# Attention layer of a graph network: source numbers in a load of their own, and six idle products a pair on TensorE

### What does this kernel compute?

```python
h = (x @ W).reshape(num_nodes, heads, C)
a_src = jnp.sum(h * att_src, axis=-1)
a_dst = jnp.sum(h * att_dst, axis=-1)
e = a_src[src] + a_dst[dst]
e = jnp.where(e > 0, e, NEG_SLOPE * e)
m = jax.ops.segment_max(e, dst, num_segments=num_nodes)
ex = jnp.exp(e - m[dst])
den = jax.ops.segment_sum(ex, dst, num_segments=num_nodes)
alpha = ex / den[dst]
msg = h[src] * alpha[:, :, None]
out = jnp.zeros((num_nodes, heads, C), h.dtype).at[dst].add(msg)
return jnp.mean(out, axis=1) + b
```

### What was edited?

The array `meta` is loaded in two parts into two tiles. The source numbers (`mg`) are loaded in the pair's own turn as soon as the gathers of the pair four before have landed, and the gathers wait for this load alone. The target numbers (`meta`, columns 4 to 8; the last four columns are no longer loaded) and `ad` are loaded two turns later. On TensorE `t6` begins with six bf16 products of 512 columns into a tile that `t6` then overwrites.

```diff
+        mg = sbt(ph, "mgt", [128, 4, 2, 4], I32)
+        meta = sbt(ph, "metat", [128, 4, 2, 4], I32)
...
+            def load_src(j):
+                k = j.slot(4)
+                c = keep(e, regs, j, e.value_load(tb[0:1, ds(j.at() * 2, 1)], min_val=0, max_val=NCH - 2))
+                if not j.first(4):
+                    wait_sync(e, l_g[k], 128 * j.uses(4, -1), s_sync)
+                e.dma_start(mg[:, k, :, :], d["meta"][ds(c, 2), :, 0:4].rearrange("a p s -> p a s")).then_inc(l_mg[k], 16)
...
-                e.dma_start(meta[:, k, :, :], d["meta"][ds(c, 2), :, :].rearrange("a p s -> p a s")).then_inc(l_mt[k], 16)
+                e.dma_start(meta[:, k, :, :], d["meta"][ds(c, 2), :, 4:8].rearrange("a p s -> p a s")).then_inc(l_mt[k], 16)
...
-            pipeline(e, T, U, D, [(0, load)])
+            pipeline(e, T, U, D, [(0, load_src), (2, load)])
...
-                wait(e, l_mt[k], 48 * j.uses(4))
+                wait(e, l_mg[k], 16 * j.uses(4))
...
-                                             bass.IndirectOffsetOnAxis(ap=meta[:, k, h, s:s + 1], axis=0)).then_inc(l_g[k], 16)
+                                             bass.IndirectOffsetOnAxis(ap=mg[:, k, h, s:s + 1], axis=0)).then_inc(l_g[k], 16)
...
+                for _ in range(6):
+                    e.matmul(FR[q][:, 0:512], onesb[:, :], onesb[:, 0:1].to_broadcast([128, 512]), start=True, stop=True)
                 e.transpose(FR[q][:, 0:128], US[:, q, :], ident[:, :])
```

More of the change, by code:

```diff
@@ L1758, in phase_gat @@
     ident, ones, TAB, ADT = v["ident"], v["ones"], v["TAB"], v["ADT"]
+    onesb = v["onesb"]
     with ExitStack() as ph:
-        meta = sbt(ph, "metat", [128, 4, 2, 12], I32)
+        mg = sbt(ph, "mgt", [128, 4, 2, 4], I32)
+        meta = sbt(ph, "metat", [128, 4, 2, 4], I32)
         G = sbt(ph, "Gt", [128, 4, 4, 2, 130])
@@ L1781, in phase_gat @@
         FR = [pst(ph, f"FR{k}", [128, 512]) for k in range(2)]
+        l_mg = [sem(f"g_mg{k}") for k in range(4)]
         l_mt = [sem(f"g_mt{k}") for k in range(4)]
@@ L1819, in _ @@
             T = load_pairs(e, tb)
+            regs = [e.alloc_register(f"g_chunk{k}") for k in range(4)]
+            def load_src(j):
[4 more added lines that the diff above has]
+                e.dma_start(mg[:, k, :, :], d["meta"][ds(c, 2), :, 0:4].rearrange("a p s -> p a s")).then_inc(l_mg[k], 16)
             def load(j):
                 k = j.slot(4)
-                c = e.value_load(tb[0:1, ds(j.at() * 2, 1)], min_val=0, max_val=NCH - 2)
+                c = e.snap(regs[k], min_val=0, max_val=NCH - 2)
                 bases = base(e, j, 0), base(e, j, 1)
@@ L1867, in outside @@
                 e.tensor_tensor(neq[:, q, :, :, :], iob[:, q:q + 1, :, :].to_broadcast([128, 4, 2, W]),
-                                meta[:, k, :, 4:8].rearrange("p a s -> p s a").unsqueeze(3).to_broadcast([128, 4, 2, W]),
+                                meta[:, k, :, :].rearrange("p a s -> p s a").unsqueeze(3).to_broadcast([128, 4, 2, W]),
                                 ALU.not_equal).then_inc(s_nq, 1)
```

### What did one profiled run look like?

How to read it: one execution, slowest core, us unless ns; L and a number is a source line. 1 busy time by engine, 2 the same in 40 slices (tenths; PEclk the granted TensorE clock), 3 DMA queues, 4 the chain that set the end, 5 groups by cost and what they waited for, 6 DMA issues and landing times. The chain is left out here.

```text
span 5608.1 us, 126358 instructions
## 1 busy us (share of the span) xinstructions
PE 4272.4 (76%) x30418; PEld 3188.6 (57%) x30418; DVE 3881.8 (69%) x11000; ACT 2691.2 (48%) x6742; POOL 3717.3 (66%) x3867
## 2 busy tenths in 40 slices
PE   4999999999999997779999974666666666666663
PEld 4666666666666664457777743444444444444443
DVE  5888888888888886756666664555555555555557
ACT  3666666666666663167777742222222222222226
POOL 3777777777777772056666615777777777777772
PEclk7999999999999998878888875555555555555555
DMA  7555555555555553311111112222222222222231
GB/s 186 147 147 148 148 145 148 148 148 148 148 146 150 146 147 93 99 48 46 47 46 45 45 25 48 54 55 54 54 54 54 54 54 54 54 54 54 54 52 50
DMA packets 511007, 504.19 MB, mean 90 GB/s; under 512 B 308247, under 2 KB 370272, under 8 KB 510623
## 3 DMA queue, kind: packets, MB, share of 16 engines
q0 software_dynamic: 122832, 255.14, 19.2%
q1 hardware_dynamic: 317254, 130.23, 10.5%
q10 hardware_dynamic: 70794, 117.58, 6.3%
HBM read 476.88 MB, written 25.63 MB: 90 GB/s over the span
## 5 line engine op out<-in xcount | busy, mean ns | idle before, releaser
L1846 POOL DMA_INDIRECT Gt<-TAB,metat x1632 | 1565.9, 960 | 617.0 <-issue 497.0
L605 POOL DMA_INDIRECT G<-Atab,ms x1616 | 1545.2, 956 | 517.4 <-issue 483.3
L1305 POOL DMA_INDIRECT Gc<-XS,metac x560 | 539.1, 963 | 339.0 <-issue 189.2
L1978 PE MATMUL MT<-ident,M 128*128 128x128 f32 x816 | 227.4, 434 | 686.7 <-DVE M L1876 686.7
L1941 ACT ACTIVATE TE<-MT,ad 128x512 f32<-128x512 f32 x204 | 140.2, 687 | 926.5 <-DVE lt L1885 926.5
L742 PE MATMUL Z<-WB,ZR 96*128 96x128 f32 x3232 | 451.0, 283 | 161.9 <-DVE EE L628 125.5
L680 ACT ACTIVATE EE<-EE 128x512 f32<-128x512 f32 x404 | 254.8, 631 | 616.0 <-DVE EE L628 608.0
L1978 PEld LDWEIGHTS MT<-ident,M 128*128 128x128 f32 x816 | 145.8, 217 | 704.8 <-DVE M L1876 704.8
L742 PEld LDWEIGHTS Z<-WB,ZR 96*128 96x128 f32 x3232 | 394.9, 193 | 212.4 <-issue 106.3
L647 DVE TENSOR_TENSOR_SCAN ST<-mm,ST,ET 128x512 f32<-128x512 bf16 x404 | 514.5, 1273 | 0.7 <-issue 0.7
L649 DVE TENSOR_TENSOR_SCAN ST<-mm,ST,ET 128x512 f32<-128x512 bf16 x404 | 506.6, 1254 | 0.0
(11 more groups left out here) (290 smaller groups left out, 9046.4 us busy)
## 6 DMA issues: line engine op xcount, KB each, us to landing
mm<-MM ACTq DMA_DIRECT2D x202, 512.0 KB
ZR<-in_eft SPq DMA_DIRECT2D x202, 256.0 KB
Gt<-TAB,metat POOLq DMA_INDIRECT x1632
tb<-DF SPq DMA_DIRECT2D x202, 128.0 KB
G<-Atab,ms POOLq DMA_INDIRECT x1616
dq<-DQ SPq DMA_DIRECT2D x12, 768.0 KB, 5.9
Gc<-XS,metac POOLq DMA_INDIRECT x560, 2.5
ad<-ADT SPq DMA_DIRECT2D x408, 0.2 KB
```

What stands on the lines that cost most here:

```text
L605: e.indirect_dma_start(G[:, k, s, :], None, Atab, bass.IndirectOffsetOnAxis(ap=ms[:, k, s:s + 1], axis=0)).then_inc(l_g[k], 16)
L1305: e.indirect_dma_start(G[:, k, s, :], None, XS, bass.IndirectOffsetOnAxis(ap=meta[:, k, s:s + 1], axis=0)).then_inc(l_g[k], 16)
L1846: e.indirect_dma_start(G[:, k, s, h, :], None, TAB, bass.IndirectOffsetOnAxis(ap=meta[:, k, h, s:s + 1], axis=0)).then_inc(l_g[k], 16)
```

### What were the times without the change?

| what | value |
|---|---|
| time, median of 3 runs | 5588.8 us (5588.45 to 5597.23) |
| time of the profiled execution | 5609.97 us |
| its span | 5608.1 us |
| mean granted TensorE clock | 0.763 |
| busy: TensorE, VectorE, ScalarE, GpSimd | 76%, 69%, 48%, 66% |
| gathers of the attention layer (L1846, GpSimd) | 1632 of 960 ns |
| first and last of them start at | 3399.0 us and about 5463 us |

### Faster or slower?

New time over old: 1.0064, so slower.

The change made the kernel slower: 5622.99 us (median of 10 runs, 5618.36 to 5634.52) against 5588.62 us of the kernel before, run beside it (10 runs, 5577.72 to 5599.74). The ratio is 1.0064, with a 95% interval of 1.0053 to 1.0074, so 34.4 us by the medians.

A forecast was written before the change was run, and what follows sets the result against it. GpSimd's gathers were taken as the limit: 204 pairs of 10.1 us, some 2,060 us, unchanged by loads or products. No gain or loss was added, so 5588 us was predicted, range 5575 to 5640.

The forecast's parts named there:

- GpSimd sets the pace of the attention layer: Attention layer: GpSimd's gathers, 958 ns each with 0.30 us gaps, fill the middle; a pair takes 10.1 us.
- the new loads are worth nothing: Gathers' index loads: earlier source numbers remove no GpSimd wait, except 1 to 2 us possibly before the first gather.
- The price of the six products on TensorE: TensorE, each pair: six products cost 2.8 us at half clock, 1.0 us over the slack; 1.4 at full clock.
- they raise the clock at least part of the time: TensorE in the attention layer: some 85% busy at half clock with the products, so the clock rises from 0.50.
- The way named for a slower time: Attention layer: clock stays 0.50, TensorE and VectorE loop exceeds eight gathers, about 5,790 us; slower had chance 0.20.
- the gathers' number, size and price stay: GpSimd in the attention layer: the change leaves the gathers as they were, 958 ns each, eight a pair.
- the slack of VectorE: VectorE's wait for gathered rows, 1.79 us a pair, was taken to hold six full-clock products of 1.4 us.

### Why was the prediction wrong?

The forecast was no change, 5588 us, in a range of 5575 to 5640; it came out 34.4 us slower, which is inside the range but is the outcome that had been given a chance of 0.20. That the range held it was luck, as no step of the forecast gave a loss of this kind.

- That GpSimd sets the pace of the attention layer was right. Before and after, its gathers and the 0.30 us between them fill the middle of the layer, and VectorE waits for gathered rows, 1.79 us a pair of chunks before and 1.21 after.
- That the new loads are worth nothing was right. With them alone the kernel took 5590.5 us, a ratio of 1.0001 (0.9991 to 1.0011).
- The price of the six products on TensorE was right: they took 2.77 us where the clock stayed at half, against 2.8 forecast. That they raise the clock at least part of the time was right too: in the middle of the layer it had a mean of 0.75 after and 0.50 before, with TensorE 66% busy where some 85% had been put down for the clock at half. The way named for a slower time, a clock that stays at 0.50 and a loop of TensorE and VectorE longer than eight gathers (5,790 us), did not happen, and no run shows what it would have cost.
- The step that failed is the sentence that the gathers' number, size and price stay. The price rose: 1,632 gathers took 1592.2 us instead of 1565.9, and 165 of them were over 1000 ns instead of 43. I took the slack of VectorE, its 1.79 us of waiting a pair, as time in which a delay is free. It was free for VectorE, but where its instructions fall against GpSimd's gathers was not.

The main cause: the products delay VectorE's leaky step (`TE<-TE`, the larger of a score and 0.2 times the score) within a pair. In most pairs before, it began 7.5 us after the mask (`M<-neqt,Gt`, the VectorE instruction that waits for the gathered rows). After, it begins some 8.2 us after the mask in about half of the pairs, which is still harmless. In the others, whose masked scores TensorE turns at half clock (1.12 us against 0.66), it begins some 8.5 us after it, and there it runs across the start of the next pair's first gather. A gather that starts while VectorE is in an instruction with two SBUF inputs waits for its end: in one pair of the changed kernel the first gather began 0.17 us into the leaky step, took 1.33 us instead of 0.95 and ended 0.82 us after it. First gathers went from a mean of 950 to 1094 ns, second ones, many of which then start under the mask, from 951 to 991; the eighth, some of which the leaky step had held before, fell from 1023 to 967. That is 26.3 us over the layer. Another 6.4 come after the last gather, most of them likely in the last turns, where no gathers are left to hide the products.

Four runs bear it out. The products put alone into the old kernel gave 5625.4 us. The kernel before with the leaky step delayed by two idle VectorE instructions, with no product and the clock at 0.50, gave 5616.6 us, a ratio of 1.0052 (1.0035 to 1.0070), though VectorE had slack for it. The changed kernel with the leaky step's first input in PSUM, all products kept, gave 5589.0 us, a ratio of 0.9999 (0.9989 to 1.0008) to the kernel before. And the loads alone, without the products, gave no loss: 5590.5 us.

By the Trainium skill, "SBUF — State Buffer", section "Who interferes with whom", a VectorE instruction with two SBUF inputs contends with a GpSimd instruction that reads SBUF. The traces agree, if the gather is taken as such a reader, since its source numbers lie in SBUF: over the traces of these four runs and of the kernels before and after, all 545 gathers that began inside the leaky step or a mask with two SBUF inputs (over 0.05 us after its start and 0.2 us before its end) were held, and none of the 554 that began inside one whose only or first input is in PSUM. By the same section of the Trainium skill, the order of issue decides which of the two has to wait. The traces agree here too: the 109 leaky steps with two SBUF inputs that began within 0.03 us of a gather's start lengthened no gather, and took 0.69 to 0.75 us themselves instead of 0.684. That a shared port is what holds them is the Trainium skill's account; the runs show which instructions hold and for how long.

What stays open: gathers that nothing held took 944 to 962 ns, with a mean of 945.6 in one profile and 950.0 in another. That is some 7 us over the 1,632 gathers, which moves single profiles, and its cause is not known.

### What carries over to other kernels?

When GpSimd's gathers set the pace, look at which VectorE instructions run as they start: the length of each gather, by its place in the loop, shows it before the mean does. Slack in the waits of an engine off the critical path is not free room if its instructions can hold the engine that is on it; a shift of the leaky step by 0.7 to 1 us cost 0.5 to 0.6 per cent here with nothing added to the limit's own work. Giving that instruction one input from PSUM took the loss back, though it took 0.745 us instead of 0.684.

### What did the runs show of the hardware that was not expected?

Which of the two waits has a sharp border (worked out from the traces of all kernels here whose leaky step has two SBUF inputs). The 35 leaky steps that began 0.03 to 0.06 us before a gather all held it: the gathers took 1.44 to 1.47 us, and the steps their usual 0.684. The 109 that began later than that, up to 0.03 us after the gather's start, held none: the gathers took 0.944 to 0.956 us, and the steps 0.69 to 0.75. So VectorE lost at most 0.07 us to a gather, and a gather up to 0.53 us to the leaky step. With the step's first input in PSUM, 12 steps that began as near to a gather's start took their usual 0.745 us, and no gather was longer. A held gather ended 0.82 us after the end of the instruction that held it.

With the products the granted clock did not settle: it was 0.50 from 4598.5 to 4604.5 us and 1.00 from 4605.0 to 4611.5, and went on changing like this. So the four transposes with which TensorE turns a pair's masked scores, ten microseconds apart, took 1.12 us in one pair, 0.66 in the next and 1.11 in the one after it. It is the pairs with slow turnings that hold the next pair's first gather: of 103 pairs whose turnings took 0.8 us or more, 96 were followed by a first gather of over 1000 ns, of the 99 faster ones 3 (worked out from the trace). The turnings of three pairs in a row:

```profile
4600.84 1.12 PE L1990 MATMUL MT<-ident,M 128*128 128x128 f32 x4 [3.12 <-DVE M L1888]
...
4610.92 0.66 PE L1990 MATMUL MT<-ident,M 128*128 128x128 f32 x4 [2.47 <-DVE M L1888]
...
4621.30 1.11 PE L1990 MATMUL MT<-ident,M 128*128 128x128 f32 x4 [3.13 <-DVE M L1888]
```
